# The result copied from the running sums two blocks early, and the last two blocks' rows accumulated onto the result

## The diff under test

SyncE copies `total` to the output once the scatters of blocks 0 to 16 have landed (`LATE = 2`), not after all 19 blocks, and waits for the last scatters only at the end. GpSimd waits for that copy before the first scatter of block 17, and the scatters of blocks 17 and 18 go onto the output itself. The output has no spare rows, so these scatters carry a bound on the index: rows with an index above 4,095 are dropped. In the last block alone, VectorE weighs each tile right after its bias, where it used to add all four biases and then weigh all four.

```diff
--- before.py
+++ after.py
@@ -30,6 +30,8 @@
 MB = 4 * P
 MLP_BLOCKS = (TOKENS // MB, 2 * TOKENS // MB + EXPERTS - 1)
 SLOT_BLOCKS = EXPERTS * TOKENS // MB + 1
+
+LATE = 2
 
 H0 = EXPERTS + 2
 PAYLOAD = H0 + D
@@ -1389,11 +1391,13 @@
                                 sp.wait_ge(f2_mm[l], 4 * MCH * (b - 1))
                                 sp.wait_ge(z_bias[l], 4 * (b - 1))
                             load_slot_dn(sp, b % 2, e)
-                        sp.wait_ge(add_done, 64 * nblk)
+
+                        sp.wait_ge(add_done, 64 * (nblk - LATE))
                         for q in range(4):
                             rs = slice(q * TOKENS // 4, (q + 1) * TOKENS // 4)
                             sp.dma_start(out[rs, :], total[rs, :]).then_inc(out_done, 16)
                         sp.wait_ge(out_done, 64)
+                        sp.wait_ge(add_done, 64 * nblk)
 
                 @block.gpsimd
                 def _(pool):
@@ -1418,11 +1422,21 @@
                         pool.wait_ge(g_in, 64 * (b + 1))
 
                     def add_rows(b):
+
+                        late = b >= nblk - LATE
+                        if b == nblk - LATE:
+                            pool.wait_ge(out_done, 64)
                         for t in range(4):
                             pool.wait_ge(z_gate[l], 4 * b + t + 1)
-                            pool.indirect_dma_start(
-                                out=total, out_offset=bass.IndirectOffsetOnAxis(ap=idx[b % 2][:, t, 0:1], axis=0),
-                                in_=y[:, t, :], in_offset=None, compute_op=ALU.add).then_inc(add_done, 16)
+                            to = bass.IndirectOffsetOnAxis(ap=idx[b % 2][:, t, 0:1], axis=0)
+                            if late:
+                                pool.indirect_dma_start(
+                                    out=out, out_offset=to, in_=y[:, t, :], in_offset=None, compute_op=ALU.add,
+                                    bounds_check=TOKENS - 1, oob_is_err=False).then_inc(add_done, 16)
+                            else:
+                                pool.indirect_dma_start(
+                                    out=total, out_offset=to, in_=y[:, t, :], in_offset=None,
+                                    compute_op=ALU.add).then_inc(add_done, 16)
                         pool.wait_ge(add_done, 64 * (b + 1))
 
                     power(0)
@@ -1511,14 +1525,16 @@
                         for t in range(4):
                             dve.wait_ge(f2_mm[l], 4 * (MCH * b + MCH - 1) + t + 1)
                             dve.tensor_tensor(y[:, t, :], down_ps[t], db, ALU.add).then_inc(z_bias[l], 1)
-
-                    def weigh(b, t0):
+                            if b == nblk - 1:
+                                weigh(b, t, 1)
+
+                    def weigh(b, t0, n=2):
                         if l:
                             dve.wait_ge(g_in, 64 * (b + 1))
                             dve.wait_ge(cw_done, b + 1)
                         else:
                             dve.wait_ge(zgate_in, 32 * (b + 1))
-                        for t in (t0, t0 + 1):
+                        for t in range(t0, t0 + n):
                             dve.wait_ge(z_bias[l], 4 * b + t + 1)
                             if l:
                                 dve.scalar_tensor_tensor(out=y[:, t, :], in0=y[:, t, :], scalar=cw[b % 2][:, t:t + 1],
@@ -1590,8 +1606,6 @@
                         if piece_of(n):
                             split_lo(*piece_of(n))
                     add_bias(nblk - 1)
-                    weigh(nblk - 1, 0)
-                    weigh(nblk - 1, 2)
 
                 @block.tensor
                 def _(pe):
```

## The program it belongs to

```python
# layer 1, after attention; x: (B, N, 288)
xn = _modulate(_ln(x), sh_mlp, sc_mlp)
xf = xn.reshape(-1, C)
gate_logits = xf @ w_gate
topk_logits, topk_idx = jax.lax.top_k(gate_logits, TOP_K)          # TOP_K = 2 of 4 experts
gates = jax.nn.softmax(topk_logits, axis=-1)
cw = jnp.sum(jax.nn.one_hot(topk_idx, NUM_EXPERTS) * gates[..., None], axis=1)
hmid = jax.nn.gelu(jnp.einsum('tc,ech->eth', xf, w1) + b1[:, None, :], approximate=True)
eo = jnp.einsum('eth,ehc->etc', hmid, w2) + b2[:, None, :]
moe = jnp.einsum('te,etc->tc', cw, eo).reshape(B, N, C)
return x + g_mlp[:, None, :] * moe
```

## The kernel as it stood

| what | us |
|---|---|
| median of 3 runs | 1712.63 (1710.04 to 1720.46) |
| the profiled execution: its own time | 1712.12 |
| the profiled execution: its span | 1710.4 |
| SyncE's wait for the copy to the result, at the end of the span | 14.4 |
| TensorE busy | 1559.1 (91% of the span) |
| VectorE busy | 1051.9 (61%) |
| GpSimd busy | 445.5 (26%) |

### Profiler output for the unedited kernel

One profiled execution on the slowest core, in us unless ns is written; L12 is line 12 of the kernel. 1 busy time (PEld: TensorE's weight loads), 2 busy tenths in 40 slices (PEclk: granted clock), 3 DMA queues, 4 the chain that ended last, 5 costly groups with the idle time before them and its releaser, 6 DMA issues. The chain is left out here.

```text
span 1710.4 us, 37681 instructions
## 1 busy us (share of the span) xinstructions
PE 1559.1 (91%) x15108; PEld 1416.8 (83%) x15108; DVE 1051.9 (61%) x2533; ACT 706.8 (41%) x1626; POOL 445.5 (26%) x456
## 2 busy tenths in 40 slices
PE   5599999995999996999999997399999999999993
PEld 1599999984898995899999986288988988888883
DVE  2468787865767676577877764245555555555551
ACT  1366666653444433666666542122222322223220
POOL 1001111110001012011333324314443444434442
PEclk9699999997999998999999995599999999999996
DMA  9735566537366753022343435556877878778745
GB/s 289 173 93 142 148 166 168 153 109 212 98 225 204 227 182 83 27 75 73 110 113 113 113 114 191 193 193 223 268 214 257 252 224 266 214 256 254 235 122 143
DMA packets 137519, 295.78 MB, mean 173 GB/s; under 512 B 23840, under 2 KB 97920, under 8 KB 132352
## 3 DMA queue, kind: packets, MB, share of 16 engines
q1 hardware_dynamic: 118000, 261.15, 48.2%
q0 software_dynamic: 17664, 32.06, 8.6%
q10 hardware_dynamic: 1680, 0.15, 0.1%
HBM read 219.26 MB, written 78.77 MB: 174 GB/s over the span
## 5 line engine op out<-in xcount | busy, mean ns | idle before, releaser
L291 PE MATMUL scores<-hs,up 128*128 128x512 f32 (+1 forms) x1701 | 440.3, 399 | 4.0 <-DVE hs L1490 4.0
L291 PEld LDWEIGHTS scores<-hs,up 128*128 128x128 f32 (+1 forms) x1701 | 309.2, 190 | 61.3 <-DVE hs L1490 5.0
L1473 ACT ACTIVATE gel<-scores,bup 128x512 f32<-128x512 f32 x171 | 117.8, 689 | 420.9 <-PE scores L291 420.9
L1570 DVE CAST gelu_hi<-gel 128x512 fp32r<-128x512 f32 x243 | 109.3, 450 | 287.2 <-ACT gel L1473 286.6
L291 PE MATMUL gemm<-hs,wqk 128*128 128x256 f32 (+1 forms) x1792 | 244.0, 288 | 4.7 <-ACT qkT L749 3.3
L291 PEld LDWEIGHTS gemm<-hs,wqk 128*128 128x128 f32 (+1 forms) x1792 | 223.3, 190 | 8.8 <-ACT qkT L749 4.4
L1638 PE MATMUL probT_ps<-dn,gelu_hi 128*128 128x288 f32 x972 | 207.6, 302 | 0.9 <-DVE y L1513 0.9
L1638 PE MATMUL gemm<-dn,gelu_hi 128*128 128x288 f32 x972 | 200.4, 295 | 0.0
L1638 PEld LDWEIGHTS probT_ps<-dn,gelu_hi 128*128 128x128 f32 x972 | 163.9, 189 | 16.8 <-issue 1.7
L1423 POOL DMA_INDIRECT total<-y,idx x76 | 128.3, 1688 | 175.3 <-DVE y L1524 158.5
L1572 DVE TENSOR_TENSOR gelu_lo<-gel,gelu_hi 128x512 fp32r<-128x512 f32 x243 | 168.7, 694 | 8.4
(11 more groups left out here) (190 smaller groups left out, 2482.8 us busy)
## 6 DMA issues: line engine op xcount, KB each, us to landing
dn<-dn_d SPq DMA_DIRECT2D x19, 2736.0 KB, 10.3
up<-up_d SPq DMA_DIRECT2D x19, 2304.0 KB, 9.2
rows<-blank SPq DMA_DIRECT2D x33, 588.0 KB, 7.4
moda_bc<-mod_a SPq DMA_DIRECT2D x64, 288.0 KB
modf_bc<-mod_f SPq DMA_DIRECT2D x64, 288.0 KB, 6.9
htok<-rows SPq DMA_DIRECT2D x19, 588.0 KB, 12.6
gate_bc<-gate_a SPq DMA_DIRECT2D x64, 144.0 KB
up_d<-up SPq DMA_DIRECT2D x8, 1152.0 KB, 5.6
```

Of the source, the lines that this page charges most:

```text
L291: mm = pe.matmul(dst, stationary(a, rows), moving(b, rows), start=(n == 0), stop=(n == len(PAIRS) - 1))
L1473: act.activation(gel[n % 3][:, :], up_ps[n % 2], ACT.Gelu_apprx_tanh, bias=bias[:, m:m + 1]).then_inc(gelu_sb[l], 1)
L1570: dve.tensor_copy(gelu_hi[n % 3][:, :], gel[n % 3][:, :]).then_inc(g_hi[l], 1)
```

## Timing with the edit

New time over old: 0.9971, so close to no change.

The changed kernel takes 1708.6 us (median of 20 runs, 1703.77 to 1715.0), the kernel before 1712.77 us in 20 runs beside them: a ratio of 0.9971, 95% interval 0.9957 to 0.9985. It is faster, by 0.3% or 4 to 5 us, where 13 were forecast. The profiled span (of one execution of each kernel) went from 1710.4 to 1705.9 us. From here on positions within these profiled executions are compared, since single runs spread by several us.

The account below looks back on a forecast made before the run. The prediction took the kernel to end on a serial tail, the result copy last: 1712.6 - 18.3 (17.3 copy, 1.0 earlier scatter) + 5.2 (TensorE stall) = 1699.5 us, range 1694.0 to 1704.5 us.

Parts of the forecast that it names:

- The copy off the tail: End of the kernel: starting the result copy at 1640.95 us removes 17.3 us with every compute engine idle.
- The copy holds up block 17's gathers, and through them TensorE: Blocks 17 to 18: late gathers delay GpSimd's power and VectorE, so TensorE stalls about 8.9 - 3.7 = 5.2 us.
- the forecast's own sum: Block 17's gathers land at about 1641 + 14.4 + 2.3 = 1657.7 us, 8.9 us later than before.
- the 2.3 us set behind the copy for the gathers: Block 17: last term of the gathers' landing time, added after the copy's 14.4 us.
- The slack of 3.7 us: Before TensorE's down product of 1657.54 us: 1657.54 - 5.05 - 1648.8 = 3.7 us of delay to the power absorbed.
- its unlikely slow case: Block 18: stall drops TensorE's clock, up to 30 us more, and bounded scatters cost 2 us each; slower by over 1% 0.03.
- That the gathers would land only when the copy was through: Block 17: gate gathers issued as the copy starts land only after it, at about 1657.7 us, 8.9 us later.
- the forecast's reason: Block 17: the hardware queue leaves the software queue little, as when it took 98.7% of the engines from 1630 to 1634 us.
- the forecast's other sum: Whole kernel: if the gathers slip in between the copy's packets, the stall vanishes and the time is 1694.5 us.
- The last block weighed tile by tile: Last block: weighing each sum right behind its bias starts the first scatter about 1.0 us earlier.
- The index bound: Scatters onto the output: the bound on the index was expected to cost little.

## Looking back

### Why the prediction was wrong

The forecast was 1699.5 us (range 1694.0 to 1704.5), 13 us less than before; 1708.6 us was measured, a ratio of 0.9971 (0.9957 to 0.9985), and the profiled span went from 1710.4 to 1705.9 us. The main cause: taking the copy to the result off the end gained 12.1 us and not 17.3, because GpSimd's drain of 4.78 us came to light behind it, and the early copy cost about 9 us, by stalling TensorE at the start of block 18, and not 5.2. The account of the stall named the right chain, and two of its terms were too small; the drain was missing altogether. (In each block GpSimd gathers the gate rows, computes a power for the next block's row weights and scatters the weighed rows; VectorE adds the bias to the down products and weighs them; the blocks are numbered 0 to 18.)

**The copy off the tail: the whole 17.3 us between the last landing and the end were counted as gain, as if every compute engine were idle in them.** That step failed. When its last DMA has landed, GpSimd runs a drain (the DRAIN instruction at the end of its program) of 4.78 us before the program ends. In the kernel before, this ran from 1693.2 to 1698.0 us, hidden by the copy; in the changed kernel it runs from 1700.9 to 1705.7 us with nothing beside it. The gain here was 12.1 us, not 17.3. With the last block's four scatters left out (1697.05 us, where the kernel before took 1710.32), the drain began right behind GpSimd's last gathers and ran under VectorE's work, and the span ended 0.3 us after the last weighing, which shows that it was the drain and no fixed close. The Trainium skill (VectorE: DVE Perf Modes, section "The DRAIN you can't avoid") says that the drains of a kernel's preamble and postamble take about 12 ns on every engine. Those at the end of this MLP are far longer, in the changed kernel 0.7 us on ScalarE, 0.5 to 0.7 on VectorE, 2.6 on TensorE and 4.78 on GpSimd, and for them the measurement decides.

**The copy holds up block 17's gathers, and through them TensorE: 5.2 us were forecast.** The forecast said that the gathers of the gate rows would land late, GpSimd's power behind them, then VectorE's row weights, and that TensorE would stand still for want of VectorE. That mechanism was right, the size was not: 9.0 to 9.4 us. Without the copy (1696.08 us) the stretch from block 17's first gather to the end was 55.3 us instead of 64.5; with the copy in place but the power computed before the gates landed (1696.79 us) it was 55.1. The second run shows that the loss does not come from shared bandwidth acting on the compute engines: it passes through GpSimd, which waits for the gates ahead of the power that VectorE needs. Starting the copy only after block 17's gates had landed (1703.88 us) took TensorE's wait away too, but then block 17's scatters waited for the copy, block 18's gates were late behind them, and 4.5 us stayed lost. Two terms of the forecast were short:
- The gathers landed 11.0 us later than before (11.5 less the 0.5 us that this run was behind already), not 8.9. I had taken for the copy SyncE's wait of 14.4 us, but that begins only when the last of the four DMAs has been issued. In the kernel before, the last one was issued at 1694.97 us and landed 15.0 us later, so from the first issue (1693.07 us) the copy took 16.9 us. Beside the gathers it took 18.9 us (1641.15 to about 1660.0), and the gathers landed with it: GpSimd went on at 1660.26 us. Put into the forecast's own sum, 1641 + 16.9 + 2.3 = 1660.2 us comes close to that, but by luck: the 2.3 us set behind the copy for the gathers did not occur, and the copy grew by 2.0 us. The slack of 3.7 us was right: TensorE's down product came 7.2 us later on the same base (7.65 less the 0.45 us that this run was behind), so 3.8 us were absorbed. The landings of the copy before, of the copy after and of block 17's gathers after:

```profile
DMA to landing us min/median/max: 6.3/10.7/15.0
DMA to landing us min/median/max: 5.9/11.7/17.0
DMA to landing us min/median/max: 10.4/13.7/14.9
```

- In the 7.0 us in which TensorE waited its granted clock fell from 1.00 (2.4 GHz) to 0.50 (1.2 GHz), and it stayed there up to 1669 us, 4 us into the resumed work; in the kernel without the copy, where TensorE does not wait, it was 1.00 throughout. The first down product of block 18 was 7.65 us late, the last block's first bias 9.5: 1.85 us were lost there. The first twelve of these matmuls took 3.2 us, where later ones took 1.6. The forecast had the clock only in its unlikely slow case, there for most of block 18 and up to 30 us.

**That the gathers would land only when the copy was through** came true, though GpSimd's software queue was not shut out by SyncE's hardware queue as the forecast's reason had it. In 12 us that they shared, the queues of the kernel after show (packets, MB, share of 16 engines, from 1644 to 1656 us):

```profile
q1 hardware_dynamic: 151, 3.80, 83.4%
q0 software_dynamic: 128, 0.43, 19.4%
```

Of the gathers' 192 packets and 0.59 MB, 128 packets and 0.43 MB moved in this time between the copy's, at about one of theirs, 3.4 KB on average, for one of the copy's of some 25 KB. That fits what the Trainium skill says in DMA: Bandwidth & Descriptors, section "Queues, rings and completion order", that each DMA engine takes turns between the queues that have work, packet by packet. So the small packets get their turns but wait for a large one at each: issue to landing of a gather went from 3.2 us (median) to 10.4 to 14.9. The forecast had leaned on the 4 us from 1630 to 1634 in which a scatter issued at 1629.98 us moved no packet. About 2 of these would have been silent anyway: the last block's first scatter of the same kernel, issued at 1683.52 us with no other DMA traffic, moved its first packet at about 1685.7 us. Had the gathers landed as before, the forecast's other sum was 1712.6 - 18.3 = 1694.3 us (it says 1694.5).

**The last block weighed tile by tile: 1.0 us forecast.** It gave 0.8, from 2.8 to 2.0 us between the first bias and the first scatter. (The last down matmul ended at 1681.8 us and not near 1681.3, as the forecast read it; nothing was worked out from that.)

**The index bound: little cost forecast.** It cost nothing measurable on GpSimd (1.57 us for an issue, 1.56 before). From first issue to last landing the last block's scatters took 8.5 us instead of 9.55, a gain of 1.05 us. They moved 0.59 MB before and 0.00 MB after, as the software queue shows (packets, MB, share; before from 1683.5 to 1693 us, after from 1692 to 1698 and from 1697 to 1706):

```profile
q0 software_dynamic: 576, 0.59, 54.3%
q0 software_dynamic: 288, 0.00, 2.4%
q0 software_dynamic: 288, 0.00, 1.6%
```

So with these inputs all 512 slots of the last block are pads, and the bound drops them. That it is the dropped bytes which shorten the landing was read from the two traces, not tried by itself.

In sum, as differences from the forecast of the span: tail behind the last landing +5.2 (4.8 of it the drain, the rest the last semaphores), stall +4.3 (0.45 of it is that this run was behind before block 17 already), weighing +0.2, dropped rows -1.05, together +8.65 us; the forecast was -13.1, and -4.5 was measured.

### What to carry to other kernels

Moving work off a serial tail uncovers what had run under it: before counting the whole stretch as gain, look at what every other engine still does in it, here the drain with which GpSimd leaves a program that issues DMAs. A large copy moved into a busy phase was priced here not by its bandwidth but by the small transfers that start in the same microseconds, and by who waits for them in order: computing the power before the wait for the gates, a small reordering, brought the kernel to 1696.79 us, a ratio of 0.9910 (0.9878 to 0.9943), with the copy exactly where it was. The duration of several DMAs issued in a row is to be counted from the first issue, not from the wait that follows the last.

### What the runs showed of the hardware

- GpSimd's drain at the end of an MLP that issued indirect DMAs took 4.78 us whenever its last scatter had just landed, in the changed kernel, in three of its variants and in the kernel before alike, and 4.45 us behind its last gathers; at the end of layer 0's MLP, in which it issued none, 0.9 to 1.4 us. That it is the DMAs which make it long was not tried.
- The profile put SyncE's wait of 4.9 us for that drain down to TensorE's queue. TensorE's last matmul lay 15 us back; only the DRAIN rows name the right engine.
- A copy of 4.72 MB within DRAM, in four DMAs, took 16.9 us from first issue to last landing alone, 17.0 us beside TensorE's work (started behind block 17's gates, 1650.52 to about 1667.5) and 18.9 us (1641.15 to about 1660.0) beside four gathers of 0.59 MB together.
